# A macaron layer on one core: ScalarE's table sets by name, and scatters of two blocks without waits

### What is the reference?

```python
x = x + 0.5 * ffn(LN(x))      # first FFN: routed
x = x + attn(LN(x))           # the mixer, below, and its gated FFN
x = x + 0.5 * ffn(LN(x))      # second FFN: same weights as the first

# ffn: shared + routed
shared = (silu(x @ sw1) * (x @ sw2)) @ sw3
w, idx = top_k(softmax(x @ rw + rb), 2)      # of 8 experts, w normed to sum 1
routed = sum over the two of w * ((silu(x @ ew1[e]) * (x @ ew2[e])) @ ew3[e])

# mixer
z, xBC, dt_raw = split(rmsnorm(x) @ in_proj)
u, B, C = split(silu(conv4(xBC)))            # B and C normed
dt = softplus(dt_raw + dt_bias)
# per token: S = 1/(1 + dt^2 A); w = S*(w - dt*A*y + dt*B*u); y = y + dt*w; o = y . C
h = x + ((o + D*u) * silu(z)) @ out_proj
attn = h + (silu(n @ gate) * (n @ up)) @ down     # n = rmsnorm(h)
```

### What was edited?

In the mixer's body on ScalarE two table sets are loaded by name, one for exponential and logarithm, one for silu, sine and arctangent, and the two steps of the inverse are placed ahead of the sines. On GpSimd the waits for earlier landings are kept for the first three blocks of the second FFN and left out for the fourth and fifth.

```diff
 EARLY = 5
+PACED = 3
...
-                if NB <= turn < NB + EARLY and i % 2 == 0:
+                if NB <= turn < NB + PACED and i % 2 == 0:
                     pool.wait_ge(scattered, 16 * (turn * 2 * TT + i))
                 pool.indirect_dma_start(xs, bass.IndirectOffsetOnAxis(pos[:, n, i:i + 1], 0),
...
+            def exp_ln_set(at):
+                if at(-5) or at(-4):
+                    act.preload_act_table_set("natural_log_exp_and_others")
+
+            def silu_sin_set(at):
+                if at(-6):
+                    act.preload_act_table_set("silu_and_others")
+
             def body(at):
                 do(theta, at(-5))
                 do(hnt_copy, at(-8))
                 do(root, at(-5))
+                do(inverse_ln, at(-5))
+                do(inverse_exp, at(-5))
+                silu_sin_set(at)
                 do(sine_c, at(-6))
                 do(h_start, at(-7))
                 do(sine_b, at(-6))
-                do(inverse_ln, at(-5))
-                do(inverse_exp, at(-5))
                 do(silu_gate, at(-8), 0)
...
                 do(arctan, at(-5))
+                exp_ln_set(at)
                 do(zt_copy, at(-4))
                 do(decays, at(-5))
```

### Where does the old version spend its time?

The page is one execution under the profiler, slowest core; times in us unless marked ns, Lnnn a source line. Parts: engine busy times, 40 slices in busy tenths (PEclk is TensorE's granted clock), DMA queues, the critical chain, the costliest instruction groups (busy, mean ns, idle before and its releaser), DMA issues.

```text
span 773.0 us, 13708 instructions
## 1 busy us (share of the span) xinstructions
PE 646.7 (84%) x3768; PEld 476.2 (62%) x3768; DVE 545.1 (71%) x1706; ACT 424.6 (55%) x745; POOL 520.0 (67%) x656
## 2 busy tenths in 40 slices
PE   3378889999935378989999999898986889999991
PEld 2245458989822135656666757576753558988861
DVE  4655756666529668886989899999863556656537
ACT  1122225545414999896999997955212224545535
POOL 3777785666645785895979869786765654666650
PEclk9988999999976678979999999899997999999996
DMA  9511223333233000000000000000000133333218
GB/s 266 166 46 50 80 71 81 90 88 90 65 112 124 0 0 2 0 2 1 1 2 1 2 7 12 18 7 22 26 25 28 46 93 86 87 86 93 73 60 290
DMA packets 49368, 46.34 MB, mean 60 GB/s; under 512 B 8456, under 2 KB 42861, under 8 KB 49296
## 3 DMA queue, kind: packets, MB, share of 16 engines
q1 hardware_dynamic: 40592, 28.54, 13.2%
q0 software_dynamic: 8704, 16.93, 6.7%
HBM read 25.30 MB, written 21.19 MB: 60 GB/s over the span
## 4 chain that ended last, share of the span: by engine, by line
PE 49%; POOL 16%; DVE 13%; issue 10%; ACT 8%; DMA 4%; SPq 0%; DVEq 0%; POOLq 0%; ACTq 0%
POOL xs L716 10%; PE ps_tr L2098 5%; PE ps_tr L1696 4%; PE ps_go L2085 4%; PE ps_go L1696 3%; PE ps_go L2098 2%; DMA xs<-rows,pos 2%; POOL ys L732 2%; PE ps_a L2072 2%; PE ps_a L2074 2%; PE ps_a L2073 2%; PE ps_b L2074 2%; PE ps_go L2046 2%; PE ps_b L2072 2%; PE ps_b L2073 2%
## 5 line engine op out<-in xcount | busy, mean ns | idle before, releaser
L732 POOL DMA_INDIRECT ys<-arena,dest x144 | 140.9, 979 | 87.1 <-issue 65.3
L716 POOL DMA_INDIRECT xs<-rows,pos x128 | 127.2, 993 | 59.1 <-issue 35.8
L1015 ACT ACTIVATE silu_a<-ps_a 128x512 f32<-128x512 f32 x32 | 19.1, 597 | 61.1 <-PE ps_a L2036 59.9
L2098 PE MATMUL ps_tr<-w_down_e,arena 128*128 x384 | 50.7, 275 | 0.0
L1543 DVE TENSOR_TENSOR hid<-silu_a,ps_a 128x512 f32<-128x512 f32 x36 | 24.8, 688 | 33.9 <-ACT silu_a L1035 33.9
L1543 DVE TENSOR_TENSOR hid<-silu_a,ps_b 128x512 f32<-128x512 f32 x36 | 24.8, 688 | 33.4 <-ACT silu_a L1035 33.4
L2098 PEld LDWEIGHTS ps_tr<-w_down_e,arena 128*128 128x128 f32 x384 | 46.7, 192 | 0.0
L1510 DVE TENSOR_TENSOR hid<-silu_a,ps_b 128x512 f32<-128x512 f32 x32 | 21.9, 686 | 35.0 <-PE ps_b L2038 33.1
L1044 ACT ACTIVATE arena<-ps_go 128x512 f32<-128x512 f32 x72 | 42.6, 592 | 2.0 <-PE ps_go L2085 2.0
L2085 PE MATMUL ps_go<-ident,hid 128*128 128x128 f32 x288 | 43.2, 272 | 0.2
L1035 ACT ACTIVATE silu_a<-ps_a 128x512 f32<-128x512 f32 x36 | 21.5, 598 | 37.2 <-PE ps_a L2074 37.2
(11 more groups left out here) (368 smaller groups left out, 2025.1 us busy)
## 6 DMA issues: line engine op xcount, KB each, us to landing
arena<-xs SPq DMA_DIRECT2D x144, 65.0 KB, 1.9
rows<-ys SPq DMA_DIRECT2D x8, 512.0 KB, 3.7
arena<-ys SPq DMA_DIRECT2D x8, 512.0 KB, 6.9
ys<-arena,dest POOLq DMA_INDIRECT x144
x<-in_L_attn_x SPq DMA_DIRECT2D x8, 256.0 KB, 4.6
arena<-in_L_ffn_ew SPq DMA_DIRECT2D x4, 512.0 KB, 7.0
xs<-rows,pos POOLq DMA_INDIRECT x128
out<-x SPq DMA_DIRECT2D x8, 256.0 KB, 2.8
```

Source lines behind the costliest of these rows:

```text
L716: pool.indirect_dma_start(xs, bass.IndirectOffsetOnAxis(pos[:, n, i:i + 1], 0), rows[:, n * TT + i % TT, :], None).then_inc(scattered, 16)
L732: pool.indirect_dma_start(ys, bass.IndirectOffsetOnAxis(dest[:, i:i + 1], 0), y_out[:, p % YRING, j, :], None, bounds_check=2 * TOK - 1, o ...
L2098: r = pe.matmul(ps_answers(p)[:, j * P:(j + 1) * P], hid_t[:, p % 2, at:at + P], w_down_e[:, bass.ds(which[2 * p + j], 1), k, :].rearrange ...
```

### How fast was the old version?

| what | value |
|---|---|
| time, median of 3 runs | 776.09 us (774.16 to 776.84) |
| profiled execution: its own time, its span | 775.01 us, 773.0 us |
| TensorE matmul (PE) busy | 646.7 us, 84% of the span |
| VectorE (DVE) busy | 545.1 us, 71% |
| GpSimd (POOL) busy | 520.0 us, 67% |
| ScalarE (ACT) busy | 424.6 us, 55% |

### Faster or slower?

Run time went down by 1.6%.

The changed kernel takes 763.78 us (763.08 to 764.24, 4 runs) beside 775.6 us for the kernel before in the same runs: a ratio of 0.9842 with a 95% interval of 0.9825 to 0.9859, so about 12 us faster. 23 us had been forecast.

The account below looks back on a forecast made before the run. The prediction took ScalarE to bound the filling rounds, TensorE the middle and GpSimd the drain. Gains of 14 + 3 + 6 = 23 us took 776 to 753 us, with 742 to 764 us to hold it 8 times in 10.

Parts of the forecast that it names:

- the scatters: Drain, fifth and fourth block on GpSimd: four landing waits of 2.1 us become 0.3 us, 7 us, of which 6 taken.
- the tables: Mixer on ScalarE: six of eight loads of 1.28 us go per full round; 14 us in filling rounds, 3 us behind.
- the filling rounds: Mixer, about 245 to 310 us: ScalarE bounds; 13 loads of 1.28 us go, 16.6 us, of which 14 taken.
- three terms: Gains of 14 us in the filling rounds, 3 us in the rounds behind them, 6 us for the drain's scatters.
- The rounds behind them: Mixer after the filling rounds, late ones included: at most a few microseconds over TensorE's 35; 3 us gained in all.
- The strongest way to the other side: Mixer: moved inverse steps delay sines 1.3 us in eight rounds, loads become waits, scatters collide; about 780 us; slower 0.03.

### Why the kernel became 12 us faster and not 23

The main cause of the outcome: the kernel gained 12 us, by about 8 us from GpSimd's scatters and about 4 us from ScalarE's tables, as the leads of the whole change stand in the trace. Of the 23 us forecast, 6 were for the scatters and 17 for the tables, of which 14 in the filling rounds (the mixer's first three rounds, from about 245 to 310 us). Between GpSimd's rstd for the fifth and for the eighth block of the second FFN it takes 56.5 us before and 48.2 us after. With the scatters changed alone that stretch is 48.5 us long (the kernel took 767.45 us, beside 777.48 us before in the same runs), with the tables changed alone 57.0 us (769.89 us). The expected gain that didn't come is all of the tables': 51 us of ScalarE's busy time went, and the lead that they left at the first of these two marks was 4.1 us (6.4 us with the tables alone, where one round had 2.7 us of better clock, as shown at the end). Of the lead of 12.5 us at the second mark 11.1 us were left at the end of the span; TensorE's clock was 0.96 from 600 to 640 us beside 1.00 before, and whether that is the whole of the 1.4 us isn't shown.

That 763.78 us lies within the forecast's range of 742 to 764 us, by 0.2 us, is narrow luck: the gain was half of the 23 us, and of the three terms one was too low and two were too high.

**The scatters: right, and a little low.** The prediction priced four waits at 2.1 us less the 0.3 us that pass without one, 7 us in all, and took 6 us, since GpSimd's last rstd stands behind them and lets the second FFN start. The scatters' idle time from the fifth block's rstd to the eighth's fell from 16.6 to 8.2 us: 8.4 us. Four waits of 2.1 us became 0.3 us each, and the idle time ahead of a scatter behind an rstd also fell, twice, from 0.70 to 0.20 us. The scatters that stand back to back now start 1.26 us apart, with 0.30 us between them; none of these rows shows a collision.

**The filling rounds: the step that failed.** The prediction took ScalarE for the bound of these rounds, counted 13 loads gone and took 14 us for them. The reading of the bound was right for the kernel before (ScalarE busy 18.73 of 19 us, from 271 to 290 us); the count was too high, and so, by a part that the clock blurs, was the price.

- The count: ten loads went there, not thirteen (one, four and five in the three rounds, where two, five and six had been counted). The set that was named for silu and sine doesn't serve the arctangent, so a full round keeps three loads, not two; and in the first round a load by name took the place of one of the two that were counted as gone. 10 x 1.28 us are 12.8 us. The Trainium skill, on the page "ScalarE: Activation LUTs", section "Table sets: the hidden batching unit", lists the arctangent in the set of the sigmoid, and says that exponential and logarithm share one set and need one load. The trace agrees as far as it goes: a load of 1.28 us stands ahead of each of the eight arctangents, and none between exponential, logarithm and exponential.
- The price: TensorE's second gate product behind the filling rounds started at 346.84 us before and at 339.16 us after, 7.7 us earlier, though TensorE's first product for dt was 0.8 us late, by a delay that stood already ahead of the mixer's first load. So ten loads of 12.8 us brought 8.5 us. With the tables changed alone the same stretch, from that first product to the second gate product, was 10.2 us shorter than before, and TensorE's clock differed: from 310 to 349 us it was granted at 0.84 before, 0.91 in the whole change and 1.00 with the tables alone. So the price is known to some us only, and lies below the 12.8 us in both. Once ScalarE had room (busy 15.74 of 19 us from 271 to 290 us), it waited, between 250 and 290 us: 2.2 us for GpSimd at an arctangent, 1.3 us for VectorE at a copy of features, 1.3 us for TensorE. The prediction had named VectorE and TensorE as the engines that come close; in its own stretch from 271 to 290 us GpSimd was nearer, busy 15.86 of 19 us beside 12.67 and 13.72 us. VectorE's busy time from 251 to 271 us rose from 14.00 to 18.74 of 20 us.
- What holds them now is open in part. With two of GpSimd's steps moved forward (the product that feeds the arctangent, and the spread of B and C for TensorE) the filling rounds kept their length (the fifth dt product at 360.3 us beside 360.7 us), though the kernel took 759.75 us, by a gain in later rounds. With VectorE relieved of some 3 us of sums on top of that, this product came 2.5 us earlier, of which about 1.7 us goes with a higher clock. No single engine was shown to hold these rounds.

**The rounds behind them: a second step that failed, a loss where 3 us of gain were taken.** The prediction was right that TensorE bounds the middle and that loads taken away there shorten nothing, and wrong to put 3 us on these rounds. The lead of TensorE's gate and up products fell from 7.7 us behind the filling rounds to 4.2 us at the up product of the last block but one (557.17 beside 553.02 us). In the whole change TensorE waits 6.6 us there, from 290 to 500 us, for the copy behind the load by name, where before it waited 0.5 us. But that load's place isn't the cause by itself: moved behind the copy, it freed TensorE from all but 0.5 us of that wait, and the kernel took 765.19 us, no less than 763.78 us. TensorE's waits for VectorE rose from 7.7 to 10.8 us, and its clock was lower. With a sine computed in place of the arctangent, so that the eight loads ahead of it go too, the kernel took 761.0 us; the span was 3 us shorter for loads of 10 us, and 1.6 of these 3 us stood already ahead of the first of them. ScalarE's time had stopped being worth its length. What exactly holds TensorE back in these rounds stays open.

**The strongest way to the other side** was that the inverse's steps, now ahead of the sines, delay these by 1.3 us in each round. They didn't: the sine of a middle round starts 15.0 us behind the dt product before and after, since the load ahead of the exponential that stands before the inverse went, 1.28 us, where two steps of 0.63 us came in.

### What carries over to other kernels?

- When an engine is full only because it reloads state between steps, price the removal round by round by the distance to the second fullest engine, not by the time of the reloads: here 51 us of ScalarE gave 4 to 6 us of lead.
- A wait for a transfer in the queue of an engine that holds the chain costs its whole length, and its price can be read from one row: 2.1 us with the wait and 0.3 us without it, four times, made 7 of the 8 us.
- Before counting a reload as gone, look up for each function on the path whether the set that stays serves it. A wait that vanishes isn't yet a gain: the load put behind the copy that TensorE waited for freed it from 6 us of waits, and the kernel didn't become faster.

### What did the runs show of the hardware?

A switch of ScalarE's set cost 1.31 us from the end of one function to the start of the next: 274.64 to 275.95 us, for a load of 1.28 us. The same page of the Trainium skill, section "What ACT_TABLE_LOAD costs", gives the load as about 1283 ns, which the rows show to the nanosecond, and adds a drain of about 1380 ns for each switch; no such second part stands in these rows, and the measurement decides.

TensorE's clock can hide or make a lead of some us. The whole change and the kernel with the tables alone run the same instructions in the mixer up to its late rounds. Their fourth dt products start at 322.42 and 322.50 us, their fifth at 360.69 and 358.04 us. Between these the stretch from 330 to 340 us (columns as in the stretches above) was granted 0.66 in the whole change:

```profile
330.00:340.00 10.00, 9.67 (x38) 5.90 (x39) 8.57 (x15) 7.77 (x14) 9.75 (x11) 0.66 0.01 2
```

and the full clock with the tables alone:

```profile
330.00:340.00 10.00, 9.30 (x45) 5.24 (x46) 9.70 (x19) 8.79 (x16) 9.84 (x10) 1.00 0.01 2
```

That is a difference of 2.7 us in one round from the clock alone, between its levels of 1.2 and 2.4 GHz, of the order of what was being sought. Ahead of it, from 320 to 330 us, TensorE had been busy 7.09 and 7.17 of 10 us, at the full clock in both; what made the difference isn't shown. A lead between two profiles should be read at several marks, with the clock beside it.
